# The last output transfer in two halves of 64 rows, one issued by SyncE and one by ScalarE

## The chip, the cores and the metric

The kernel runs on one core of one Trainium2 chip. The metric is device microseconds of one execution; lower is better. The result of a kernel is the median of its runs.

## What is computed

Two batch rows of 512 tokens with 128 channels pass four residual layers. Layer 0 is a dense layer with a LoRA term mixed by the conditioning vector; layer 1 is a gated MLP with a shared expert and the two best of eight experts, chosen for each batch row; layers 2 and 3 are masked, conditioned linear layers. Cut to what matters:

```python
x = x + (x @ W_base.T + b_base + 2.0 * lora(x, cond_8, As, Bs))          # layer 0
w, sel = top_2(softmax(cond_8)); w = w / w.sum(-1)                       # per batch row
x = x + sum_k w_k * mlp(x, skill[sel_k]) + mlp(x, shared)                # layer 1
#   mlp(x, gate, up, down) = (gelu(x @ gate) * (x @ up)) @ down
for weight, mask, bias in ((w2, mask2, bias2), (w3, mask3, bias3)):      # layers 2 and 3
    w_bot = einsum('bg,got->bot', cond_8, weight * mask)
    x = x + einsum('bnt,bot->bno', x, w_bot) + bias
return x                                                                 # (2, 512, 128), float32
```

## The kernel before

The kernel is written by hand for each engine: five instruction streams that meet in semaphores. SyncE fetches most inputs and issues outputs, ScalarE (Activation) computes gelu and copies and issues some transfers, VectorE does products and sums, GpSimd forms the low parts of split operands, and TensorE multiplies. Matrix products of float32 are made from three products of rounded parts (high times high, low times high, high times low), and the MLP runs in 24 steps: two batch rows, three experts (the shared one and two chosen), four chunks of 128 hidden columns each. Layers 2 and 3 are folded into one matrix `w23` for each batch row and one bias, `bias23`, so that the output is one product and one addition.

The tokens of a batch row lie as 128 partitions with four tokens each: partition p holds tokens 4p to 4p+3. The output buffer `out_sb` has the shape 128 partitions, 2 batch rows, 4 tokens, 128 channels. It leaves in four transfers, each of 128 partitions and two tokens (`first` is tokens 0 and 1, `second` tokens 2 and 3): 1 KB from each partition, 128 KB in all.

The end of the kernel goes so. GpSimd adds the bias to the first half of batch row 0, and SyncE sends it (line 284). TensorE's last products, `output(1, half)`, run for half 1, then half 0 (`TAIL_ORDER`, lines 808 and 809). VectorE adds the bias to three halves in the function `output` (line 548): the second half of row 0, then the second half of row 1, then the first half of row 1; each addition raises `out_ready` by one. ScalarE waits for 1 and sends the second half of row 0 (line 432), SyncE waits for 2 and sends the second half of row 1 (line 286), and ScalarE waits for 3 and sends the first half of row 1 (line 434). Transfers issued by SyncE go to queue q1 and raise `out_done`; those of ScalarE go to queue q10 and raise `act_out_done`, by 16 each. Each of the two engines waits at the end of its stream until its own two output transfers have landed. Then all engines meet at the end of the block (shown as line 67), and the program ends.

Of the kernel before, what the change touches and what calls it, by code (L numbers as in the profile page):

```python
# [13 lines left out]
P = 128  # L14
# [3 lines left out]
def cond_resid_kernel(  # L18
# [44 lines left out]
    def weight_set(b, k):  # L63
        return 0 if k == 0 else 2 * b + k

    ctx = ExitStack()
    with ctx:

        def sb(name, shape, dt=F32):
            return ctx.enter_context(nc.sbuf_tensor(name, shape, dt))  # L70

        def sem(name):
            return ctx.enter_context(nc.semaphore(name))
# [58 lines left out]
        out_sb = sb("out_sb", [P, B, NT, D])  # L132
# [38 lines left out]
        out_done = sem("out_done")  # L171
# [49 lines left out]
        out_ready = sem("out_ready")  # L221
        out_raw_ready = sem("out_raw_ready")
        out00_ready = sem("out00_ready")
        act_out_done = sem("act_out_done")
# [26 lines left out]
        @block.sync  # L251
        def _(sp):
            x_v = x.rearrange("b (p n) d -> b p n d", n=NT)
            sp.dma_start(b_nat[:], lora_b.rearrange("e (q l) r -> q e (l r)", l=BL)).then_inc(lora_b_in, 16)
            sp.dma_start(x_nat[:, 0], x_v[0]).then_inc(x_in[0], 16)
            sp.dma_start(w_raw[:, 0, 2].rearrange("p (c d) -> p c d", c=NC),
                         shared_down.rearrange("(c p) d -> p c d", p=P)).then_inc(w_in[0][2], 16)
            sp.dma_start(x_nat[:, 1], x_v[1]).then_inc(x_in[1], 16)

            def fetch_experts(b):  # L260
                for k in range(2):
                    e = sp.value_load(top_idx[0:1, b, k:k + 1], min_val=0, max_val=E - 1)
                    s = weight_set(b, k + 1)
                    sp.dma_start(w_raw[:, s, 0], skill_gate[bass.ds(e, 1)].rearrange("a h i -> (a h) i")) \
                        .then_inc(w_in[s][0], 16)
                    sp.dma_start(w_raw[:, s, 1], skill_up[bass.ds(e, 1)].rearrange("a h i -> (a h) i")) \
                        .then_inc(w_in[s][1], 16)
                    sp.dma_start(w_raw[:, s, 2].rearrange("p (c d) -> p c d", c=NC),
                                 skill_down[bass.ds(e, 1)].rearrange("a (c p) d -> p (a c) d", p=P)) \
                        .then_inc(w_in[s][2], 16)  # L270

            sp.wait_ge(topk_step, 2 * B + 1)
            fetch_experts(0)
            for layer, (w, m) in enumerate([(w_l2, mask_l2), (w_l3, mask_l3)]):
                sp.dma_start(mask_nat[:, layer, 0], m).then_inc(mask_in, 16)
                sp.dma_start(gw[:, layer], w.rearrange("g o t -> o g t")).then_inc(gw_in, 16)
            sp.dma_start(bias2_col[:], bias_l2.rearrange("(p a) -> p a", a=1)).then_inc(bias2_in, 16)
            sp.dma_start(bias3_row[:, 0], bias_l3.partition_broadcast(P)).then_inc(bias3_in, 16)
            fetch_experts(1)

            out_v = out.rearrange("b (p n) d -> b p n d", n=NT)
            first, second = slice(0, NT // 2), slice(NT // 2, NT)
            sp.wait_ge(out00_ready, 1)
            sp.dma_start(out_v[0][:, first], out_sb[:, 0, first]).then_inc(out_done, 16)
            sp.wait_ge(out_ready, 2)
            sp.dma_start(out_v[1][:, second], out_sb[:, 1, second]).then_inc(out_done, 16)
            sp.wait_ge(out_done, 2 * 16)

        @block.gpsimd
        def _(pool):  # L290
# [66 lines left out]
        def _(act):  # L357
# [71 lines left out]
            out_v = out.rearrange("b (p n) d -> b p n d", n=NT)  # L429
            first, second = slice(0, NT // 2), slice(NT // 2, NT)  # L430
            act.wait_ge(out_ready, 1)
            act.dma_start(out_v[0][:, second], out_sb[:, 0, second]).then_inc(act_out_done, 16)
            act.wait_ge(out_ready, 3)
            act.dma_start(out_v[1][:, first], out_sb[:, 1, first]).then_inc(act_out_done, 16)
            act.wait_ge(act_out_done, 2 * 16)

        @block.vector
# [396 lines left out]
```

## Time and profile before

| what | us |
|---|---|
| median of three runs | 66.54 |
| lowest and highest run | 66.51 and 68.4 |
| the profiled execution, whole time | 66.63 |
| its span, first to last instruction | 64.8 |

The page of the profile shows one execution. The granted TensorE clock is at its full level over the whole span. Times of instructions are counted from the start of the span; what lies around the span (66.63 less 64.8) is start and end of the program. Instructions that only issue a transfer, wait or branch are not counted as busy, so after the last VectorE addition the page shows no engine busy, though the span goes on. A transfer has an issue (its duration on the issuing engine's sequencer), packets (which the 16 DMA engines of the core move) and a landing (the semaphore reaches its value). A share of DMA is the mean over the 16 engines.

### The profile page before, as it was taken

Reading aid. Unit: us, or ns where it says so; the run is one execution under the profiler, and the core shown is the slowest. Engines: PE = TensorE matmul, PEld = TensorE weight load, DVE = VectorE, ACT = ScalarE, POOL = GpSimd, SP = SyncE. Lnnn points to the kernel's source line nnn. Section 1 sums busy time; section 2 is a strip of 40 time slices with the busy share of each in tenths; the row PEclk is TensorE's granted clock in tenths of the full one; section 3 lists DMA queues with packets and bytes.
Section 4 is the critical chain, followed back from the end, with each engine's and each line's share of the span. In section 5 each row is a group of like instructions: output and inputs, shape, how many; then the busy total and the mean of one; then the engine's idle time right before and its main releaser. Section 6 shows DMA issues by size and latency. Waiting matters only on the chain.

```text
span 64.8 us, 1076 instructions
## 1 busy us (share of the span) xinstructions
PE 60.7 (94%) x288; PEld 48.9 (75%) x288; DVE 48.1 (74%) x97; ACT 37.8 (58%) x74; POOL 28.9 (45%) x34
## 2 busy tenths in 40 slices
PE   5987999999999999999999999999999999999930
PEld 2316888888888888888888888888888888889920
DVE  0135376887699587399999979979899947898660
ACT  0283366699987973997779644466444853453000
POOL 4711459368758577877555950000007193004000
PEclk9999999999999999999999999999999999999999
DMA  0499999999779900000000000000000000000224
GB/s 0 83 276 365 241 357 337 334 301 290 98 254 379 314 26 0 0 10 0 0 0 0 0 0 0 0 0 0 10 0 0 0 0 0 0 0 0 81 95 147
DMA packets 8438, 6.48 MB, mean 100 GB/s; under 512 B 1265, under 2 KB 7026, under 8 KB 8434
## 3 DMA queue, kind: packets, MB, share of 16 engines
q1 hardware_dynamic: 7552, 5.51, 29.4%
q0 software_dynamic: 160, 0.52, 2.2%
q10 hardware_dynamic: 722, 0.40, 2.0%
q8 instruction: 2, 0.03, 0.2%
q14 instruction: 2, 0.02, 0.1%
HBM read 5.91 MB, written 0.52 MB: 99 GB/s over the span
## 4 chain that ended last, share of the span: by engine, by line
PE 85%; DMA 6%; DVE 4%; issue 1%; DVEq 0%
PE up_ps L680 9%; PE gate_ps L683 8%; PE up_ps L686 8%; PE up_ps L683 8%; PE gate_ps L680 8%; PE gate_ps L686 8%; PE acc_ps L697 7%; PE acc_ps L699 7%; PE acc_ps L696 7%; DMA b_nat<-in_L_cond_Bs 6%; DVE out_sb L548 2%; PE gate_ps L750 2%; DVE x2T L593 1%; PE up_ps L632 1%; PE gate_ps L612 1%; PE up_ps L731 1%
## 5 line engine op out<-in xcount | busy, mean ns | idle before, releaser
L303 POOL TENSOR_TENSOR w_lo<-w_raw,w_hi 128x512 fp32r<-128x512 f32 x15 | 19.4, 1293 | 10.9 <-ACT w_hi L377 7.8
L406 ACT ACTIVATE gelu_g<-gate_ps 128x512 f32<-128x512 f32 x24 | 14.3, 599 | 14.9 <-PE gate_ps L686 14.2
L542 DVE TENSOR_TENSOR h_lo<-up_ps,h_hi 128x512 fp32r<-128x512 f32 x23 | 15.7, 681 | 0.2
L534 DVE SCALAR_TENSOR_TENSOR up_ps<-up_ps,route_w,gelu_g 128x512 f32<-128x512 f32 x15 | 11.4, 757 | 5.5 <-PE up_ps L686 5.2
L399 ACT ACTIVATE h_hi<-up_ps 128x512 fp32r<-128x512 f32 x23 | 13.7, 595 | 0.6 <-DVE up_ps L532 0.6
L680 PE MATMUL up_ps<-x_hi,w_hi 128*128 128x512 f32 x24 | 9.3, 394 | 0.0
L683 PE MATMUL gate_ps<-x_hi,w_lo 128*128 128x512 f32 x24 | 9.2, 390 | 0.0
L686 PE MATMUL up_ps<-x_lo,w_hi 128*128 128x512 f32 x24 | 9.2, 390 | 0.0
L683 PE MATMUL up_ps<-x_hi,w_lo 128*128 128x512 f32 x24 | 9.2, 389 | 0.0
L680 PE MATMUL gate_ps<-x_hi,w_hi 128*128 128x512 f32 x22 | 8.6, 390 | 0.0
L686 PE MATMUL gate_ps<-x_lo,w_hi 128*128 128x512 f32 x22 | 8.6, 389 | 0.0
L377 ACT ACTIVATE w_hi<-w_raw 128x512 fp32r<-128x512 f32 x13 | 8.2, 635 | 0.5 <-DVE w_hi L475 0.5
L696 PE MATMUL acc_ps<-h_hi,w_hi 128*128 128x512 f32 x21 | 8.3, 397 | 0.0
L699 PE MATMUL acc_ps<-h_lo,w_hi 128*128 128x512 f32 x21 | 8.2, 390 | 0.0
L697 PE MATMUL acc_ps<-h_hi,w_lo 128*128 128x512 f32 x21 | 8.2, 390 | 0.0
L532 DVE TENSOR_TENSOR up_ps<-up_ps,gelu_g 128x512 f32<-128x512 f32 x8 | 5.5, 698 | 1.8 <-PE up_ps L683 0.7
L512 DVE SCALAR_TENSOR_TENSOR misc_ps<-gw,cond_row,misc_ps 128x256 f32<-128x256 f32 x14 | 6.3, 479 | 0.0
L335 POOL TENSOR_TENSOR wres<-wmask,ident 128x512 f32<-128x512 f32 x1 | 1.3, 1294 | 10.7 <-DVE wmask L575 10.7
L686 PEld LDWEIGHTS up_ps<-x_lo,w_hi 128*128 128x128 f32 x24 | 4.5, 188 | 0.9
L683 PEld LDWEIGHTS up_ps<-x_hi,w_lo 128*128 128x128 f32 x24 | 4.5, 188 | 0.9
L680 PEld LDWEIGHTS up_ps<-x_hi,w_hi 128*128 128x128 f32 x24 | 4.4, 188 | 0.9
L683 PEld LDWEIGHTS gate_ps<-x_hi,w_lo 128*128 128x128 f32 x24 | 4.4, 188 | 0.9
(127 smaller groups left out, 82.5 us busy)
## 6 DMA issues: line engine op xcount, KB each, us to landing
w_raw<-in_L_cond_skill_gate SPq DMA_DIRECT2D x4, 256.0 KB, 4.5
w_raw<-in_L_cond_skill_up SPq DMA_DIRECT2D x4, 256.0 KB, 4.8
w_raw<-in_L_cond_skill_down SPq DMA_DIRECT2D x4, 256.0 KB, 5.2
gw<-in_L_cond_weight SPq DMA_DIRECT2D x2, 512.0 KB, 5.9
x_nat<-in_x SPq DMA_DIRECT2D x2, 256.0 KB, 4.7
w_raw<-in_L_cond_shared_gate POOLq DMA_DIRECT2D x1, 256.0 KB, 4.6
w_raw<-in_L_cond_shared_down SPq DMA_DIRECT2D x1, 256.0 KB, 4.9
w_raw<-in_L_cond_shared_up POOLq DMA_DIRECT2D x1, 256.0 KB, 5.4
```

Source lines behind the costliest of these rows:

```text
L303: nc.gpsimd.tensor_tensor(w_lo[:, ws, m], w_raw[:, ws, m], w_hi[:, ws, m].bitcast(F32), ALU.subtract).then_inc(w_lo_ready, 1)
L377: nc.scalar.activation(w_hi[:, s, m], w_raw[:, s, m], ACT.Copy).then_inc(w_hi_ready, 1)
L399: nc.scalar.activation(h_hi[:, s % H_SLOTS], up_ps[s % UPS][:], ACT.Copy).then_inc(h_hi_ready, 1)
L406: nc.scalar.activation(gelu_g[:, s % GELUS], gate_ps[s % GATES][:], ACT.Gelu_apprx_tanh) \
L534: nc.vector.scalar_tensor_tensor(up[:], up[:], route_w[:, b, k - 1:k], gelu_g[:, s % GELUS], ALU.mult, ALU.mult).then_inc(h_ready, 1)
L542: nc.vector.tensor_tensor(h_lo[:, s % H_SLOTS], up_ps[s % UPS][:], h_hi[:, s % H_SLOTS].bitcast(F32), ALU.subtract).then_inc(h_lo_ready, 1)
L680: last = mm(ps[:], w_hi[:, ws, m, cols], x1_hi[:, b], start=start, stop=stop)
L683: last = mm(ps[:], w_lo[:, ws, m, cols], x1_hi[:, b], start=start, stop=stop)
L686: last = mm(ps[:], w_hi[:, ws, m, cols], x1_lo[:, b], start=start, stop=stop)
L696: mm(acc_ps[b][:], w_hi[:, ws, 2, cols], h_hi[:, i], start=s % HALF == 0, stop=False)
L697: mm(acc_ps[b][:], w_lo[:, ws, 2, cols], h_hi[:, i], start=False, stop=False)
L699: mm(acc_ps[b][:], w_hi[:, ws, 2, cols], h_lo[:, i], start=False, stop=s in (HALF - 1, SUMMED)) \
```

## The change

The transfer of the first half of batch row 1 is issued in two parts. SyncE gets a wait for the third addition and sends partitions 0 to 63; ScalarE sends partitions 64 to 127. SyncE's final wait counts three transfers instead of two; ScalarE's still counts two.

```diff
             sp.wait_ge(out_ready, 2)
             sp.dma_start(out_v[1][:, second], out_sb[:, 1, second]).then_inc(out_done, 16)
-            sp.wait_ge(out_done, 2 * 16)
+
+            sp.wait_ge(out_ready, 3)
+            sp.dma_start(out_v[1][0:P // 2, first], out_sb[0:P // 2, 1, first]).then_inc(out_done, 16)
+            sp.wait_ge(out_done, 3 * 16)
...
             act.wait_ge(out_ready, 3)
-            act.dma_start(out_v[1][:, first], out_sb[:, 1, first]).then_inc(act_out_done, 16)
+            act.dma_start(out_v[1][P // 2:P, first], out_sb[P // 2:P, 1, first]).then_inc(act_out_done, 16)
             act.wait_ge(act_out_done, 2 * 16)
```

## Rows read from the trace of the kernel before

**Rows 1.** The page's first part: busy us, share of the span, instructions.
```profile
PE 60.7 (94%) x288; PEld 48.9 (75%) x288; DVE 48.1 (74%) x97; ACT 37.8 (58%) x74; POOL 28.9 (45%) x34
```

**Rows 2.** Chain of waits, 61 to 65 us: start, us, what.
```profile
...
61.39 0.84 DVE out_sb L548 x2
...
62.26 0.42 DVE out_sb L548
```

**Rows 3.** Instructions in order of time, output issues: start, us, queue, line, operation.
```profile
59.87 0.35 SPq L284 DMA_DIRECT2D out<-out_sb  x1
...
61.85 0.37 ACTq L432 DMA_DIRECT2D out<-out_sb  x1
...
62.26 0.34 SPq L286 DMA_DIRECT2D out<-out_sb  x1
62.71 0.35 ACTq L434 DMA_DIRECT2D out<-out_sb  x1
```

**Rows 4.** Slices around the transfer of line 284: stretch, engines, PEclk, DMA share, GB/s.
```profile
60.60:60.70 0.10, 0.10 (x3) 0.07 (x2) 0.10 (x1) 0.00 (x0) 0.00 (x0) 1.00 0.00 0
60.70:60.80 0.10, 0.10 (x3) 0.10 (x2) 0.10 (x1) 0.00 (x0) 0.00 (x0) 1.00 0.47 164
60.80:60.90 0.10, 0.10 (x3) 0.10 (x2) 0.10 (x2) 0.00 (x0) 0.00 (x0) 1.00 0.94 328
...
61.20:61.30 0.10, 0.10 (x3) 0.10 (x3) 0.10 (x1) 0.00 (x0) 0.00 (x0) 1.00 0.02 0
```

**Rows 5.** The output buffer's instructions: its four transfers, issue to landing.
```profile
DMA to landing us min/median/max: 1.7/1.7/1.8
```

**Rows 6.** The same slices for the last three output transfers.
```profile
62.80:62.90 0.10, 0.00 (x0) 0.00 (x0) 0.00 (x0) 0.00 (x0) 0.00 (x0) 1.00 1.01 338
...
63.40:63.50 0.10, 0.00 (x0) 0.00 (x0) 0.00 (x0) 0.00 (x0) 0.00 (x0) 1.00 0.94 307
63.50:63.60 0.10, 0.00 (x0) 0.00 (x0) 0.00 (x0) 0.00 (x0) 0.00 (x0) 1.00 0.60 195
```

**Rows 7.** DMA packets of 59.8:61.8; queue q10 of 63.56:64.09 and of 64.055:64.12.
```profile
DMA packets 144, 0.13 MB, mean 66 GB/s; under 512 B 16, under 2 KB 144, under 8 KB 144
...
q10 hardware_dynamic: 143, 0.13, 73.0%
...
q10 hardware_dynamic: 2, 0.00, 1.7%
```

**Rows 8.** Instructions of the block's end (line 67): durations in ns, first and last start.
```profile
L67 SPq COMPARE_BRANCH  x1: 33/33/33, 64.0 to 64.0; - x1
L67 SPq DRAIN  x1: 13/13/13, 64.2 to 64.2; - x1
L67 ACTq COMPARE_BRANCH  x1: 33/33/33, 64.5 to 64.5; - x1
L67 ACTq DRAIN  x1: 8/8/8, 64.6 to 64.6; - x1
L67 SPq EVENT_SEMAPHORE  x1: 17/17/17, 64.8 to 64.8; - x1
```

**Rows 9.** Issues of weight loads by line: 264 has 128 pieces, 268 has 512.
```profile
L264 SPq DMA_DIRECT2D w_raw<-in_L_cond_skill_gate x4: 337/346/357, 6.4 to 17.7; - x4
...
L268 SPq DMA_DIRECT2D w_raw<-in_L_cond_skill_down x4: 383/384/391, 7.4 to 18.6; - x4
```

**Rows 10.** Instructions in order of time, issues at the kernel's start.
```profile
0.73 0.73 SPq L254 DMA_DIRECT2D b_nat<-in_L_cond_Bs  x1
0.73 0.38 ACTq L358 DMA_DIRECT2D cond_row<-in_cond  x1
...
1.52 0.59 SPq L255 DMA_DIRECT2D x_nat<-in_x  x1
...
1.62 0.57 ACTq L361 DMA_DIRECT2D wbase_sb<-in_L_cond_W_base  x1
1.70 0.74 POOL L297 DMA_DIRECT2D w_raw<-in_L_cond_shared_gate  x1 [0.20 <-issue]
```

## The prediction

> **What bounds the kernel now.** I read the page first. TensorE is busy for 60.7 of 64.8 us [rows 1]: over most of its length the kernel is bound by matmuls, and the change does not touch one of them. The share says nothing of the end, though, so the chain of waits comes next, cut to the last microseconds [rows 2]. It shows three VectorE additions of line 548 back to back (two from 61.39, one from 62.26), and there the chain stops: it follows instructions that count as busy, and everything behind 62.68 is transfers. So the stretch to look at is 62.68 to 64.8, 2.1 us in which no engine computes.
>
> The order of instructions around that stretch [rows 3] shows three 128 KB output transfers of 128 rows, each issued when an addition is ready: ScalarE at 61.85 (row 0, second half), SyncE at 62.26 (row 1, second half), ScalarE at 62.71 (row 1, first half). Only the last is changed. The fourth output, issued at 59.87, stands by itself, so it gives the anatomy of one transfer.
>
> From the list of the instruction's duration and the DMA share in slices of a tenth of a microsecond [rows 3, 4]: issue 59.87 to 60.22 (0.35); first packet at 60.72 or a little later, for the slice 60.60 to 60.70 is empty and the next is 0.47 busy, so about 0.50 behind the end of the issue; data to about 61.20; landed 1.7 us after the issue [rows 5], at 61.57 or so. In the middle of it the share is 0.94 at 328 GB/s, so 131,072 bytes take 0.40 us, plus some 0.1 because the 16 DMA engines don't start together.
>
> The last three run into one another. ScalarE's first (issue end 62.22, plus 0.50) starts at 62.72, and from 62.8 to 63.5 the engines are full (0.94 to 1.01) [rows 6]. SyncE's follows without a gap. The last, by 62.71 + 0.35 + 0.50, starts at 63.56: from there to 64.09 there are 143 packets of queue 10, which is ScalarE's, out of the 144 that such a transfer has [rows 7]. Just there, from 63.5 to 63.6, the share dips to 0.60 [rows 6]. It lands at 62.71 + 1.7 = 64.4; ScalarE's branch behind the wait is at 64.5, its drain at 64.6, and the closing semaphores of all engines at 64.8 [rows 8].
>
> **The change, part by part.**
>
> *Who waits.* SyncE gets a wait for the third addition. The addition ends at 62.68 and ScalarE issues at 62.71; SyncE's previous issue ends at 62.26 + 0.34 = 62.60, so it stands ready 0.1 us early and can issue at 62.71 too. Behind its wait stand only this issue and the final wait; no other engine waits for them before the end. If its previous issue took 0.1 us longer, SyncE's half would be late by the excess. Cost: 0.
>
> *The closing wait.* Now SyncE too waits until about 64.4, where it was through at 64.0. Its way from the branch to the drain is 64.0 to 64.2, ScalarE's 64.5 to 64.6 [rows 8]; rounded to tenths they differ by at most 0.1 to 0.2. Cost 0 to 0.1; I take 0, since both run the same two instructions.
>
> *Issue time.* Half the rows do not halve the issue. Sending 512 pieces took 384 ns and 128 pieces 346 ns [rows 9], 0.1 ns a piece: 64 fewer save 0.006 us. From below that is nothing. New is that two issues go out at the same instant, which the tail never shows: 61.85 to 62.22, 62.26 to 62.60 and 62.71 to 63.06 don't overlap. The nearest rows are at the kernel's start [rows 10]. SyncE and ScalarE both began at 0.73 and took 0.73 and 0.38; then 0.59 from 1.52 and 0.57 from 1.62, with a third issue by GpSimd over it. So the later half takes between 0.35 and 0.73. I take 0.46, midway between 0.35 and the 0.57 of the pair that has, like ours, one piece for each row: the GpSimd issue of that pair is absent here.
>
> *Data.* The bytes are the same and the engines are the same 16: the tail's share is already near 1, so two queues give no more rate. First half: first packet 63.56, its 64 KB need 0.20 at the rate above, plus 0.15 from first to last starter (the 0.1 read above, rounded up). Later half: 62.71 + 0.46 + 0.50 = 63.67, when the engines are still at work on the first until 63.76 to 63.91. No gap; alone it would end at 63.67 + 0.15 + 0.20 = 64.02. The end of the data therefore stays where 128 KB from 63.56 put it, about 64.09.
>
> *Completions.* A 128-row transfer has 144 packets, 16 of them tiny [rows 7]: one completion for each engine. Two transfers have 32. Two completions at the end filled 1.7% of 16 engines in 0.065 us, 0.009 us each [rows 7]. Each engine has one more: +0.01.
>
> Sum: 0 + 0 − 0.006 + 0 + 0.01 = about +0.01. The profiled execution took 66.63 (span 64.8 and 1.8 around it), so 66.64; it stands 0.09 above the median of the three runs, so against that median **66.55**.
>
> The Trainium skill speaks against the change: DMA: Bandwidth & Descriptors, Rules for kernel authors, says of two transfers to disjoint partition halves "Don't bother — they serialize", since both spread over the same 16 engines. By it the gain is zero as well; that the engines are what is shared agrees with shares near 1 at 62.8 to 63.5 [rows 6].
>
> **The rivals.**
>
> *Slower: issues are served one after the other* (66.75). At 0.73 SyncE's issue took 0.73, ScalarE's 0.38 beside it: 0.73 − 0.38 = 0.35, just one undisturbed issue behind the other [rows 3, 10]. If that holds here, the later half's first packet comes at 62.71 + 0.73 + 0.50 = 63.94, its end at 63.94 + 0.35 = 64.29 instead of 64.09: +0.20. It decides once the later issue takes over 0.53, for then 62.71 + 0.53 + 0.85 passes 64.09. Against it: that SyncE transfer had 512 pieces of 128 bytes, and the 0.59 and 0.57 pair ended only 0.08 apart; by 0.59 the cost is 0.06. The Trainium skill, Perfetto Trace Analysis, section on DMA Instruction — HWDGE, has the descriptor generator locked for exclusive use by one issuing engine; the pair at 0.73 agrees, the pair at 1.52 less.
>
> *Slower: 64 rows move at less than 128 rows' rate* (66.8). No row shows an undisturbed 64-row transfer. At half the rate a half takes 0.40; the later one ends at 63.67 + 0.15 + 0.40 = 64.22 (+0.13) if they overlap, at 63.56 + 0.15 + 0.80 = 64.51 (+0.42) if not. For it there is nothing in the rows, against it nothing either.
>
> *A little faster* (66.43). The dip at 63.5 is engines that wait for the last transfer. Two queues fed at once could start the 16 engines closer together: 0.07 of the 0.15 saved if each half starts in half the time. At most, three transfers of 0.40 from 62.72 without any gap end at 63.92, so 0.17 less. Against it: the spread may not come from the rows at all.
>
> *Fully one behind the other* (67.9). If the later half began its issue only when the first had landed (63.91 + 0.34 = 64.25), it would need another 0.85 + 0.35 + 0.34 = 1.54 and land at 65.8: +1.37. Against it: SyncE's and ScalarE's transfers at 62.26 and 61.85 overlap freely.
>
> **How the numbers follow.** No change within about 0.1 us: 0.60. Issues in turn: 0.17. Half rate: 0.07. A little faster: 0.12. Fully in turn, or a median that falls on a run like the 68.4 among the three of before: 0.03. Faster than the bound of 0.17: 0.01. A range from 66.35 (the bound of the gain) to 66.85 (issues in turn, with the SyncE drain's 0.1) leaves out half rate without overlap, full sequence and the gain beyond its bound, less than 2 in 10. Two per cent, about what a measurement of this kernel tells from no change, is 1.33 us, most of the 2.1 behind the last addition; all but 0.04 lies within it.
>
> **What would show it.** In the profile after: SyncE and ScalarE issues both at about 62.71, 64 KB each; the later one's duration near 0.46 (step right), near 0.7 (issues in turn). The slices from 63.5 on show whether a dip opens between the halves, a share near 1 without 330 GB/s would be half rate. Landing of both at 64.4 and the last semaphore at 64.8 mean no change. The prediction is wrong if SyncE's issue starts well behind 62.71, or if 64 rows prove to need less from issue to first packet than 0.85.

## The result

The kernel became slower: 67.22 us (median of four runs) against 66.53, a ratio of 1.0098 with a 95% interval of 1.0081 to 1.0115, or 0.65 us more. I had forecast 66.55 and a range up to 66.85. The difference is clear of noise and half as large as the 2% that I had called the limit of what can be told. Some executions, of before too (the 68.4 among its runs), spend some 2 us more in the matmuls of the first 10 us, so ratios are taken without them, and where a profiled execution below is of that kind (last addition at 63.8 or later) I read its tail alone, from that addition on.

The page of the kernel after, first part, and the chain of waits from 61 to 66 us:

```profile
span 65.6 us, 1077 instructions
PE 61.0 (93%) x288; PEld 48.9 (75%) x288; DVE 48.4 (74%) x97; ACT 37.7 (58%) x74; POOL 28.9 (44%) x34
...
62.41 0.42 DVE out_sb L551
```

The span is 0.7 us longer. Of that, 0.15 lies ahead of the last addition, which starts at 62.41 and not at 62.26 [rows 2]. It doesn't seem to belong to the change: this execution took 67.33 us and two other runs 67.10 and 67.11, and in e2 and e9 below, which issue from the same two engines, the same addition starts at 62.26 and 62.27. The rest, 0.55, lies behind it. First the issues of the outputs in order of time, where [rows 3] stood before, with the two new transfers from issue to landing (64 KB each):

```profile
62.01 0.38 ACTq L435 DMA_DIRECT2D out<-out_sb  x1
...
62.42 0.34 SPq L286 DMA_DIRECT2D out<-out_sb  x1
62.87 0.54 SPq L289 DMA_DIRECT2D out<-out_sb  x1
62.87 0.57 ACTq L437 DMA_DIRECT2D out<-out_sb  x1
...
out<-out_sb SPq DMA_DIRECT2D x1, 64.0 KB, 2.0
out<-out_sb ACTq DMA_DIRECT2D x1, 64.0 KB, 2.3
```

Both halves go out at 62.87, 0.03 behind the addition, as planned. But each issue takes over 0.54 where 128 rows took 0.35, and they land 2.0 and 2.3 us behind it where 128 KB took 1.7 [rows 5]. Next the slices of the same stretch (columns as in [rows 4, 6]: the last two are DMA share and GB/s):

```profile
63.60:63.70 0.10, 0.00 (x0) 0.00 (x0) 0.00 (x0) 0.00 (x0) 0.00 (x0) 1.00 0.80 267
63.70:63.80 0.10, 0.00 (x0) 0.00 (x0) 0.00 (x0) 0.00 (x0) 0.00 (x0) 1.00 0.17 41
63.80:64.05 0.25, 0.00 (x0) 0.00 (x0) 0.00 (x0) 0.00 (x0) 0.00 (x0) 1.00 0.00 0
64.10:64.20 0.10, 0.00 (x0) 0.00 (x0) 0.00 (x0) 0.00 (x0) 0.00 (x0) 1.00 0.75 182
64.20:64.30 0.10, 0.00 (x0) 0.00 (x0) 0.00 (x0) 0.00 (x0) 0.00 (x0) 1.00 0.86 184
```

The dip to 0.60 of before [rows 6] has become a hole: for a quarter of a microsecond no byte moves. When data flows again, the engines are 0.75 to 0.86 busy at only 182 to 184 GB/s; before, 1.01 went with 338. Whose packets they are is seen from the queues, first 64.04 to 64.345, then 64.345 to 64.80:

```profile
q1 hardware_dynamic: 56, 0.06, 82.3%
...
q10 hardware_dynamic: 80, 0.07, 56.7%
q1 hardware_dynamic: 24, 0.01, 9.7%
```

In the first stretch only SyncE's half moves (q1); all 80 packets of ScalarE's come after it. The halves went almost wholly one behind the other. The end of the block, as in [rows 8]:

```profile
L67 SPq COMPARE_BRANCH  x1: 33/33/33, 64.9 to 64.9; - x1
L67 SPq DRAIN  x1: 13/13/13, 65.1 to 65.1; - x1
L67 ACTq COMPARE_BRANCH  x1: 38/38/38, 65.2 to 65.2; - x1
L67 ACTq DRAIN  x1: 8/8/8, 65.3 to 65.3; - x1
```

SyncE is through at 65.1, so ScalarE's half still ends the kernel.

### The profile page after: what moved, and what is told of

Its sections match the earlier page's. It is cut to its first block, busy times and chain, and to the rows that moved or that the text cites. A ratio compares the mean times of both kernels' runs of the same rounds, so it can differ in the third digit from the quotient of the medians.

```text
span 65.6 us, 1077 instructions
## 1 busy us (share of the span) xinstructions
PE 61.0 (93%) x288; PEld 48.9 (75%) x288; DVE 48.4 (74%) x97; ACT 37.7 (58%) x74; POOL 28.9 (44%) x34
## 4 chain that ended last, share of the span: by engine, by line
PE 82%; DMA 6%; DVE 5%; issue 1%; ACT 1%; DVEq 0%; ACTq 0%
PE up_ps L683 9%; PE gate_ps L686 8%; PE up_ps L689 8%; PE up_ps L686 8%; PE gate_ps L683 8%; PE gate_ps L689 8%; PE acc_ps L700 7%; PE acc_ps L702 7%; PE acc_ps L699 7%; DMA b_nat<-in_L_cond_Bs 6%; DVE out_sb L551 2%; DVE x2T L596 1%; DVE w_hi L478 1%; PE up_ps L635 1%; PE gate_ps L615 1%
```

## The experiments

Three things could make this up: two issues at one moment, 64 rows as such, or the rows that are in a half. In what follows, "first packet" and "last completion" are read from the packet records of the trace and counted from the start of the issue; for the last transfer of before, 128 rows of 1 KB, they are 0.87 and 1.38, with 46 ns for the median packet of data. The last completion is counted to its start. The diffs are cut: most leave out `.then_inc(...)`, and all leave out the counts of the final waits and new tiles; e2, e9, e10 and e11 start from the kernel after, the others from the kernel before.

**Both halves on ScalarE (e1_both_on_act).**

```diff
-            act.dma_start(out_v[1][:, first], out_sb[:, 1, first])
+            act.dma_start(out_v[1][0:P // 2, first], out_sb[0:P // 2, 1, first])
+            act.dma_start(out_v[1][P // 2:P, first], out_sb[P // 2:P, 1, first])
```

> Both 64-row halves are issued by ScalarE, one after the other; SyncE is as before. Theory 1 (two issues at one moment are what costs): with no simultaneous issue each takes 0.35, first packets 0.85 behind each issue as before; the later half is issued some 0.4 later, so the data ends about 0.2 later than before: about 66.7. Theory 2 (64 neighbouring rows move slowly whatever issues them): packets again take longer than in the transfers of 128 rows, the DMA share is near 1 at 180 to 270 GB/s, and the end is 0.3 to 0.4 later: about 66.9. If both are needed for the loss, packets are fast here.

The two shortest of four runs took 67.41 and 67.44, worse than the change itself and beyond both theories. In order of time:

```profile
62.58 0.54 ACTq L434 DMA_DIRECT2D out<-out_sb  x1
63.16 0.60 ACTq L435 DMA_DIRECT2D out<-out_sb  x1
```

No other issue runs beside them, and they still take 0.54 and 0.60; first packets come at 1.19 and 1.27, and the median packet takes 75 ns. Neither theory had a long issue without a second one beside it. So the long issue needs no second issue.

**Split by tokens (e2_by_tokens).**

```diff
-            sp.dma_start(out_v[1][0:P // 2, first], out_sb[0:P // 2, 1, first])
+            sp.dma_start(out_v[1][:, 0:1], out_sb[:, 1, 0:1])
-            act.dma_start(out_v[1][P // 2:P, first], out_sb[P // 2:P, 1, first])
+            act.dma_start(out_v[1][:, 1:2], out_sb[:, 1, 1:2])
```

> The last transfer is split by tokens instead of partitions: SyncE sends token 0 and ScalarE token 1 of all 128 partitions (512 bytes from each), at the same moment. Theory 1: both issues take 0.5 to 0.6 again, a gap without data opens, the second transfer's first packet comes 0.3 behind the first's, and the loss stays at 0.4 to 0.6: about 67.0 to 67.1. Theory 2: all partitions take part in each transfer, so the rate is back near 330 GB/s and most of the loss is gone: 66.6 to 66.7.

Ratio to before 1.0020 (1.0006 to 1.0033), which is 0.13 us: most of the loss is gone, though the issues are still at the same moment.

```profile
62.71 0.40 SPq L289 DMA_DIRECT2D out<-out_sb  x1
62.71 0.37 ACTq L437 DMA_DIRECT2D out<-out_sb  x1
```

ScalarE's first packet comes at 0.88, SyncE's at 1.06, 0.19 later than alone, and the issues are longer by at most 0.06 than the 0.34 and 0.35 of before. That the 0.19 is the price of issuing together is not shown by itself: SyncE's queue was also still busy with its transfer of 62.26.

**One half alone (e3_half_alone).**

```diff
-            act.dma_start(out_v[1][:, first], out_sb[:, 1, first])
+            act.dma_start(out_v[1][P // 2:P, first], out_sb[P // 2:P, 1, first])
```

> Only ScalarE's 64-row half of the last transfer is sent; rows 0 to 63 of it are left out, so half of that output quarter is not written. Theory 1: a lone half is issued in 0.35, starts 0.85 behind the issue and moves at the usual rate, so it ends about 0.2 before the full transfer did: about 66.35. Theory 2: its packets are slow even alone, 64 KB take 0.4 instead of 0.2, and it ends about where 128 KB did: about 66.5.

The issue in order of time, then the packets of 65.62 to 65.86 and the queue in 65.86 to 66.33:

```profile
64.68 0.54 ACTq L434 DMA_DIRECT2D out<-out_sb  x1
...
DMA packets 0, 0.00 MB, mean 0 GB/s; under 512 B 0, under 2 KB 0, under 8 KB 0
...
q10 hardware_dynamic: 80, 0.07, 61.7%
```

Its runs took 68.78 us or more and the last addition starts only at 64.22, so the whole times of the two theories are not tested; the tail is. With nothing beside it, 64 KB land 1.99 us behind the issue, 0.26 later than 128 KB did (1.73). The hole is there (first packet at 1.19), and 61.7% of 16 engines over 0.47 us are 4.64 us; less 16 completions of 0.009 that leaves a mean of 70 ns for each of 64 packets. So a half is slow by itself. Theory 2 had the slow packets, but neither theory had the late start.

**Two issues at one moment, nothing halved (e4_collision_only).** SyncE's load of one row is added to the kernel before.

```diff
+            sp.wait_ge(out_ready, 3)
+            sp.dma_start(spare[:], b_base.rearrange("(a p) -> a p", a=1)).then_inc(out_done, 16)
```

> The last transfer is whole again (128 rows, ScalarE), and SyncE issues, at the same moment, a load of one row of 512 bytes into a spare tile. It measures the simultaneous issue by itself. Theory 1: ScalarE's issue grows from 0.35 to 0.5 or more, its first packet comes 0.2 to 0.6 later, and the time rises by as much: 66.75 to 67.1. Theory 2: nothing happens to the whole transfer: 66.5 to 66.6.

```profile
64.28 0.32 SPq L289 DMA_DIRECT2D spare<-in_L_cond_b_base  x1
64.29 0.35 ACTq L437 DMA_DIRECT2D out<-out_sb  x1
...
DMA to landing us min/median/max: 1.7/1.7/1.7
```

(The last line is ScalarE's transfer from issue to landing.) Nothing happens to it: 0.35, 0.86, 1.7, and from the last addition to the end of the span it is 2.16 us as in before. The expected 0.2 to 0.6 of theory 1 is not there. Its runs took 68.20 to 68.90 us, not the 66.5 to 66.6 of theory 2, but the extra time lies ahead of the last addition (which starts at 63.83 instead of 62.26). A one-row load is less than a half, and here the whole transfer's packets came first (at 65.15, the load's at 65.17). So a second issue at the same moment need not hold up a whole transfer; of the later one of two large transfers this says nothing.

**Which 64 rows (e5_middle_alone, e6_even_alone).** As e3, with rows 32 to 95, and with every second row:

```diff
+            act.dma_start(out_v[1][P // 4:3 * P // 4, first], out_sb[P // 4:3 * P // 4, 1, first])   # e5
+            act.dma_start(out_v[1][0:P:2, first], out_sb[0:P:2, 1, first])                           # e6
```

> Only rows 32 to 95 of the last transfer are sent, by ScalarE (the other 64 rows of it are left out). Read from the trace of the tail, not from the whole time. Theory A (it is which rows: rows 64 to 127 lie on one side of the buffer and are read through half of its ports): rows 32 to 95 lie on both sides, so the issue is back at 0.35, the first packet at 0.86 behind it and a packet at 46 ns. Theory B (it is the shape, any 64 rows): issue 0.54, first packet 1.19, and packets 75 ns. Mixed outcomes would separate the late start from the slow packets.

> Only the 64 even rows of the last transfer are sent, by ScalarE (the odd rows of it are left out). Rows from the whole buffer, but every second one. Theory A: issue 0.35, first packet 0.86, packets 46 ns. Theory B: issue 0.54, first packet 1.19, packets 75 ns, as for rows 64 to 127 alone.

The issue and the queue's packets over 0.34 us, for rows 32 to 95:

```profile
62.65 0.60 ACTq L434 DMA_DIRECT2D out<-out_sb  x1
...
q10 hardware_dynamic: 80, 0.07, 57.6%
```

and for the even rows, over 0.34 us again:

```profile
62.68 0.54 ACTq L434 DMA_DIRECT2D out<-out_sb  x1
...
q10 hardware_dynamic: 80, 0.07, 57.9%
```

The outcome is mixed, and that separates two causes. The late start stays: issues of 0.60 and 0.54, first packets at 1.25 and 1.20. The slow packets go: 57.6% of 16 engines over 0.34 us, less completions, is 47 ns a packet. So each choice of 64 rows starts late (theory B), and of these choices only the rows of one side of the buffer move slowly (theory A). The Trainium skill, SBUF — State Buffer, Door 1: The DMA port swizzle, says that transfers reach the buffer through 16 ports, and that rows 0 to 63 lie on eight of them and rows 64 to 127 on the other eight; these three runs agree (a mean of 70 ns for rows 64 to 127, 47 for either choice from both sides).

**Other counts of rows (e7, e8, e13, e14, e15) and 64 shorter rows (e12).** The line of e3 with `0:P // 4`, `0:7 * P // 8`, `0:48`, `0:80` and `0:16` rows, and with 64 rows of one token.

> Only rows 0 to 31 of the last transfer are sent, by ScalarE (96 rows of it are left out). If the extra issue time grows as rows get fewer: over 0.54; if it is one extra step for any transfer that isn't 128 rows: 0.54 again. If packets are slow because engines share the ports that 64 rows reach, then 32 neighbouring rows reach the same ports with half the packets for each engine: again near 75 ns, and the last completion some 0.15 sooner behind the first packet than with 64 rows.

> Only rows 0 to 111 of the last transfer are sent, by ScalarE (16 rows of it are left out). If any shape but 128 rows takes the longer issue: 0.54 and first packet at 1.19. If the issue depends on how many rows each of the 16 engines gets: 7 is near 8, so about 0.35 to 0.4 and 0.86 to 0.95. Packets: mostly 46 ns if the rows cover both sides of the buffer, with some slower ones.

> ScalarE alone sends rows 64 to 127 of one token, 512 bytes from each of 64 rows (the rest of the last transfer is left out). If the late start belongs to the number 64 of rows: issue 0.54, first packet 1.19. If it hangs on the 4 KB that each of the 16 engines gets from 64 rows of 1 KB: issue 0.35, first packet 0.86, as for 32 rows.

> Only rows 0 to 47 of the last transfer are sent, by ScalarE (80 rows of it are left out). If 64 is the only count with the late start: issue 0.35, first packet 0.86. If it is a band of counts around 64: issue about 0.54, first packet 1.19.

> Only rows 0 to 79 of the last transfer are sent, by ScalarE (48 rows of it are left out). If 64 is the only count with the late start: issue 0.35, first packet 0.86. If it is a band of counts around 64: issue about 0.54, first packet 1.19.

> Only rows 0 to 15 of the last transfer are sent, by ScalarE (112 rows of it are left out): one row for each engine. If 64 is the only count with the late start: issue 0.35, first packet 0.86; packets show whether 16 neighbouring rows are slow too (70 ns or more) when each engine has only one.

The issue of 48 rows, and that of 64 rows of 512 bytes, in order of time:

```profile
62.63 0.35 ACTq L434 DMA_DIRECT2D out<-out_sb  x1
```

```profile
64.53 0.54 ACTq L434 DMA_DIRECT2D out<-out_sb  x1
```

For 32 rows I had expected 0.54 or more in both cases; it is 0.35. All lone transfers in one table, in us (packet: ns of a data packet, median and mean):

| rows of 1 KB | issue | first packet | packet, median | mean | last completion |
|---|---|---|---|---|---|
| 128 (before) | 0.35 | 0.87 | 46 | 47 | 1.38 |
| 112 | 0.35 | 0.87 | 46 | 56 | 1.53 |
| 80 | 0.35 | 0.86 | 46 | 58 | 1.36 |
| 64: rows 64 to 127 | 0.54 | 1.19 | 75 | 70 | 1.64 |
| 64: rows 32 to 95 | 0.60 | 1.25 | 46 | 47 | 1.58 |
| 64: even rows | 0.54 | 1.20 | 46 | 47 | 1.52 |
| 64, 512 bytes each | 0.54 | 1.19 | 31 | 34 | 1.48 |
| 48 | 0.35 | 0.86 | 47 | 59 | 1.27 |
| 32 | 0.35 | 0.85 | 71 | 65 | 1.15 |
| 16 | 0.35 | 0.86 | 56 | 67 | 1.09 |

Of the counts tried, 64 alone starts late, with half the bytes too; 32, 48, 80 and 112 rows don't. Why just 64, no run shows; each row is one packet here, so it could as well be the number of packets. One side of the buffer is not the whole of the slow packets either: 112 and 80 rows reach both sides and still have means of 56 and 58, where 128 rows have 47. And fewer rows buy little: 112 rows end 0.15 later than 128.

**The pair without slow packets (e9_even_odd_pair).** The change with even rows on SyncE and odd rows on ScalarE.

```diff
+            sp.dma_start(out_v[1][0:P:2, first], out_sb[0:P:2, 1, first])
+            act.dma_start(out_v[1][1:P:2, first], out_sb[1:P:2, 1, first])
```

> The whole change again, but SyncE sends the 64 even rows and ScalarE the 64 odd rows, at the same moment. From the lone runs: 64 rows start late (issue 0.54, first packet 1.19) whichever rows they are, and neighbouring rows of one side have slow packets on top. If these two and the queueing of the two issues make up the loss, the packets are at 46 ns here, the second transfer's first packet stays at about 1.48 behind its issue, and its last completion comes at 1.80 instead of 1.92: about 0.42 over before, 66.9 to 67.0. If slow packets were most of the loss: 66.6 to 66.7.

The two shortest of four runs took 67.04 and 67.13; in the trace:

```profile
62.72 0.56 SPq L289 DMA_DIRECT2D out<-out_sb  x1
62.73 0.57 ACTq L437 DMA_DIRECT2D out<-out_sb  x1
```

Packets take 46 ns, the later first packet comes at 1.48 and the last completion at 1.81, as expected (1.48, taken from the change itself, and 1.80). The times lie above the expected 66.9 to 67.0 by up to 0.13; the tail accounts for 0.50 over before. Without the slow packets nearly the whole loss is there, so they are the small part of it. And the later half still starts 0.28 behind the earlier (0.30 in the change), so that wait doesn't come mainly from slow packets.

**Two ways to split without 64 rows (e10_rows_32_and_96, e11_tokens_staggered).** The first sends rows 0 to 31 by SyncE and 32 to 127 by ScalarE. The second does the last addition token by token and sends each token when it is ready:

```diff
-                nc.vector.tensor_tensor(out_sb[:, b, half * m:(half + 1) * m], ...).then_inc(out_ready, 1)
+                # for b = 1, half = 0: the same addition for token 0, then for token 1, each with its then_inc
...
+            sp.dma_start(out_v[1][:, 0:1], out_sb[:, 1, 0:1])      # behind out_ready 3
+            act.dma_start(out_v[1][:, 1:2], out_sb[:, 1, 1:2])     # behind out_ready 4
```

> The last transfer in two unequal parts at the same moment: rows 0 to 31 by SyncE, rows 32 to 127 by ScalarE. If the late start belongs to 64 rows alone: both issues 0.35 to 0.40, first packets near 0.85 to 1.05, the end 0.1 to 0.2 over before: 66.65 to 66.75. If it belongs to any two issues at one moment of less than 128 rows: issues over 0.5 and a gap without data, 66.9 to 67.1.

> The last addition is done in two parts, token 0 and token 1, and each part is sent with all 128 rows (512 bytes from each) as soon as it is ready: token 0 by SyncE, token 1 by ScalarE some 0.25 later. No 64-row transfer and no two issues at one moment. If those two are what costs, both issues take about 0.35 and start 0.85 behind, and the end is within 0.1 of before, 66.5 to 66.65: the engines are busy with the earlier transfers up to then, so little can be gained. If any split costs: 66.8 or more.

The issues of rows 0 to 31 and 32 to 127, then those of the two tokens:

```profile
64.53 0.39 SPq L289 DMA_DIRECT2D out<-out_sb  x1
64.53 0.38 ACTq L437 DMA_DIRECT2D out<-out_sb  x1
```

```profile
62.46 0.46 SPq L289 DMA_DIRECT2D out<-out_sb  x1
62.59 0.35 ACTq L437 DMA_DIRECT2D out<-out_sb  x1
```

Unequal rows: 1.0054 (1.0039 to 1.0070), with short issues and first packets at 1.09 and 0.89. So the late start of 64 rows is gone, but not the loss: I had expected 0.1 to 0.2 over before and it is 0.36 by that ratio, a time that the other theory gave, without its long issues and its gap. Packets are slower (a mean of 54 and 57 ns where 128 rows have 47) and the last completion comes at 1.62, 0.24 later than in before. ScalarE's half then lands 0.51 behind its last completion, where before has 0.35; why, no run shows. Tokens in turn: 1.0018 (1.0003 to 1.0032), or 0.12, just over the expected 0.1 and no better than before. SyncE's issue of 0.46 and first packets at 0.97 and 1.01 missed the expected 0.35 and 0.85. No split beat the whole transfer.

## Why the prediction failed, point by point

*What bounds the tail.* Right: the change acted only behind the last addition, and the anatomy of a whole 128-row transfer (issue 0.34 to 0.38, first packet at 0.84 to 0.88, data about 0.5, landing 1.7 to 1.8) held in every run.

*Who waits, the closing wait.* Right: SyncE issued at the same moment as ScalarE and its own closing steps ended 0.2 us ahead of ScalarE's.

*Issue time.* Wrong in the cause and small in the figure. I took 0.46, as a price of simultaneous issues, and held that half the rows save 0.006. Measured: 0.54 and 0.57, and 0.54 for 64 rows alone. The price belongs to the 64 rows. By the prediction's own sum an issue of 0.57 would have cost 0.04 (62.71 + 0.57 + 0.85 is 64.13, against 64.09), so this term alone is not the loss. The 0.006 had no ground in its rows either: in the trace of before, line 266 has the 128 pieces of line 264 and takes about as long as the 512 pieces of line 268 [rows 9]:

```profile
L266 SPq DMA_DIRECT2D w_raw<-in_L_cond_skill_up x4: 376/377/378, 6.9 to 18.1; - x4
```

The row that I read as a collision, 0.73 for SyncE's transfer at 0.73 beside 0.38 of ScalarE's [rows 10], was the one transfer of 64 rows in the kernel; I saw its 512 small pieces and its neighbour, and passed over its rows. It also differs in those pieces, so it would not have proved the point, but it was the nearest row in shape.

*Data: "no gap".* This is the step that failed. It took the first packet as 0.50 behind the end of the issue, which holds for 128 rows. For 64 rows it is 0.64 (62.87 + 0.54 to 64.05), so SyncE's first packet came 1.19 behind its issue and not 0.85, and the engines, done with the earlier transfer at 63.79, had nothing to do until 64.05. The later half was to start 0.96 behind its issue (0.46 + 0.50) and to need 0.35 for its data, so that it would end at 1.31, ahead of the 1.38 of the whole transfer; it started at 1.48, needed 0.44 and ended at 1.92. Of that 0.61, 0.52 is the start and 0.09 the data. As a sign of being wrong I had named only that 64 rows need less than 0.85 to the first packet, not more.

*The rivals.* Two of them happened in part, and I had given them 0.24 together and never added them. "Issues in turn": ScalarE's first packet came at 1.48, 0.30 behind SyncE's, though the sign that I had named, an issue near 0.7, was not there (0.57). "64 rows at less than 128 rows' rate": a mean packet of 72 ns in SyncE's half and 62 in ScalarE's, against 47, and the data of ScalarE's half took 0.44 where e9's took 0.33. The late start of 64 rows was in neither. "A little faster" did not happen: nothing started sooner.

The loss, from 1.38 to 1.92 for the last completion, can be laid out by the runs. This says where it lies; that a part is a cause rests on the runs without it, e9 for the slow packets, e2 and e10 for the 64 rows. Its parts are: late start +0.32 (1.19 less 0.87, e3 against before), the later half's turn +0.30 (1.48 less 1.185, after), slow packets +0.11 (0.44 less 0.33, after against e9), and −0.18 because each half has fewer packets (0.33 against the 0.51 from first packet to last completion in before). That is +0.55; measured to the landing it is 2.28 less 1.73, also 0.55. Of the 0.65 by the ratio the other 0.1 is not placed; it is within what the starts of these executions differ by (0.15 in the profiled one). Why the later half waits, behind the earlier one's issue or behind its packets, stays open.

*The rule of the Trainium skill* (DMA: Bandwidth & Descriptors, Rules for kernel authors) that halves serialize agrees with the traffic (ScalarE's packets all came after the first 56 of SyncE's), and its advice to use one 128-partition transfer held. My reading that it made the change free was the error: two halves in turn aren't free when each starts late.

## What to carry to other kernels

Before a transfer is cut, look for a row with the shape it will have: the number of rows can change how late it starts, and which rows they are how fast its packets move, so a price taken from a whole transfer does not scale down. A last transfer that is already one 128-row piece is best left whole; where it must be cut, cut along the free dimension (0.2% here) and not by rows (1.0% in halves, 0.5% as 32 and 96). And two rivals that act on different terms of one sum can come together: the range has to hold their sum.

## What the runs showed of the hardware

- A lone store of 64 rows by ScalarE takes 0.54 to 0.60 us to issue and 1.19 to 1.25 to its first packet, with 1 KB or 512 bytes a row, in each choice of rows tried (e3, e5, e6, e12); SyncE's half in the pairs is alike (0.54 and 0.56, 1.19 and 1.21; after, e9). Lone stores of 16, 32, 48, 80, 112 and 128 rows take 0.35 and 0.85 to 0.87.
- 64 rows of one side, alone, move at 75 ns a packet of 1 KB (median; mean 70, e3), 64 rows spread over both sides at 46 (mean 47; e5, e6). Means of 56 to 67 ns stand with 16, 32, 48, 80 and 112 rows counted from row 0, and 47 with 128.
- Of two simultaneous transfers the later one's first packet lags by 0.19 (128 rows each, against alone; e2) or 0.28 to 0.30 (64 rows each, against the other; e9, after); a one-row load beside a 128-row store delays it by nothing (0.35 issue, 0.86 to the first packet; e4).
